# Turned maxima of a softmax attention: one transfer from SyncE in place of six from ScalarE, and six exponential buffers in place of four

## The diff under test

The maxima are stored with the head's place in its group of four first and the group second, and are turned as two tiles of 12 heads by 125 tokens into one of 12 by 250. One transfer, issued by SyncE after its store of `hxl`, puts them into `qT`. `pT` has a slot for each of the six pairs, and an exponential waits for the value products of three groups ago, not two.

```diff
--- before.py
+++ after.py
@@ -1475,9 +1475,9 @@
         qT = c.sb("qT", [128, 2, GROUPS, S])
         kT = c.sb("kT", [128, 2, GROUPS, S])
         v = c.sb("v", [128, 2, 2, HEADS, HPB])
-        top = c.sb("top", [128, 2, 2, HEADS])
-        topT = c.sb("topT", [2 * HEADS, 2, TR])
-        pT = c.sb("pT", [128, 4, 2, 2, S])
+        top = c.sb("top", [128, 2, 2, 4, GROUPS])
+        topT = c.sb("topT", [HEADS, 2, S])
+        pT = c.sb("pT", [128, PAIRS, 2, 2, S])
         oT = c.sb("oT", [128, 2, GROUPS, S])
         inv_sum = c.sb("inv_sum", [128, 2, HEADS])
         att = c.sb("att", [128, 2, D + 1])
@@ -1494,7 +1494,6 @@
         ps_o = c.ps("ps_o", [128, 2, 256])
         ps_c = c.ps("ps_c", [128, 512])
         ps_n = ps_c[:].rearrange("p (t d) -> p t d", t=2)
-        TOP_DMAS = 2 * GROUPS
 
         loaded = c.sem("loaded")
         ones_ready = c.sem("ones_ready")
@@ -1546,9 +1545,6 @@
         def group(r, g):
             return r.b * GROUPS + g
 
-        def slot(r, p):
-            return (p + 2 * r.u) % 4
-
         def place(p, e):
             return p // 2, HPB * ((2 * p + e) % 4)
 
@@ -1568,6 +1564,10 @@
                     sp.wait_ge(xl_ready, a.b + 1)
                     sp.sem_inc(passed, 1)
                     sp.dma_start(io["hxl"][a.b], ax[0:TR, a.u]).then_inc(ax_stored[a.u], 16)
+                if b1 is not None:
+                    sp.wait_ge(topT_ready, b1.b + 1)
+                    sp.sem_inc(passed, 1)
+                    sp.dma_start(qT[HD:128:HPB, b1.u], topT[:, b1.u]).then_inc(top_in[b1.u], 16)
                 if b3 is not None:
                     sp.wait_ge(ax_stored[b3.u], b3.k * 16 + 32)
                     sp.sem_inc(passed, 1)
@@ -1607,7 +1607,7 @@
                 if turned is not None:
                     r, p = turned
                     if p == 0:
-                        pe.wait_ge(top_in[r.u], r.k * (16 * TOP_DMAS) + 32 * TOP_DMAS)
+                        pe.wait_ge(top_in[r.u], r.k * 16 + 32)
                     pe.wait_ge(p_done, number(r, p) + 1)
                 for i in range(2):
                     if forward is not None:
@@ -1669,13 +1669,15 @@
                 for j in range(2):
                     for i in range(4):
                         last = nc.tensor.matmul(ps_o[HPB * i:HPB * i + HPB, (g + r.u) % 2, 0:S], v[0:TR, r.u, j, 4 * g + i, :],
-                                                pT[0:TR, slot(r, 2 * g + i // 2), i % 2, j, :], start=(j == 0), stop=(j == 1))
+                                                pT[0:TR, 2 * g + i // 2, i % 2, j, :], start=(j == 0), stop=(j == 1))
                 last.then_inc(pv_done, 1)
 
             def turn_top(r):
                 pe.wait_ge(top_done, number(r, PAIRS) + 1)
-                nc.tensor.transpose(ps_o[0:2 * HEADS, 0, 0:TR], top[0:TR, r.u].rearrange("p t h -> p (t h)"), ident)\
-                    .then_inc(topT_ps, 1)
+                for t in range(2):
+                    last = nc.tensor.transpose(ps_o[0:HEADS, 0, t * TR:t * TR + TR],
+                                               top[0:TR, r.u, t].rearrange("p i g -> p (i g)"), ident)
+                last.then_inc(topT_ps, 1)
 
             def turn_back(r, t):
                 if t == 0:
@@ -1771,14 +1773,14 @@
             for u in range(2):
                 act.sem_inc(ax_stored[u], 16)
                 act.sem_inc(stored[u], 48)
-                act.sem_inc(top_in[u], 16 * TOP_DMAS)
+                act.sem_inc(top_in[u], 16)
             act.wait_ge(loaded, 80)
             act.wait_ge(ones_ready, 5)
 
             def exponential(r, p):
                 act.wait_ge(scoresT_ps, number(r, p) + (2 * PAIRS + 1))
-                act.wait_ge(pv_done, group(r, p // 2) + 5)
-                nc.scalar.activation(pT[0:TR, slot(r, p)], ps_t[0:TR, :, :, 0:S], ACT.Exp).then_inc(p_done, 1)
+                act.wait_ge(pv_done, group(r, p // 2) + 4)
+                nc.scalar.activation(pT[0:TR, p], ps_t[0:TR, :, :, 0:S], ACT.Exp).then_inc(p_done, 1)
 
             def read_z(r):
                 act.wait_ge(z_ps, r.b + 2)
@@ -1807,14 +1809,8 @@
 
             def read_top(r):
                 act.wait_ge(topT_ps, r.b + 1)
-                act.wait_ge(top_in[r.u], r.k * (16 * TOP_DMAS) + 16 * TOP_DMAS)
-                nc.scalar.activation(topT[:, r.u], ps_o[0:2 * HEADS, 0, 0:TR], ACT.Copy).then_inc(topT_ready, 1)
-                act.wait_ge(topT_ready, r.b + 1)
-                act.sem_inc(passed, 1)
-                for t in range(2):
-                    for g in range(GROUPS):
-                        at = t * HEADS + 4 * g
-                        act.dma_start(qT[HD:128:HPB, r.u, g, t * TR:t * TR + TR], topT[at:at + 4, r.u]).then_inc(top_in[r.u], 16)
+                act.wait_ge(top_in[r.u], r.k * 16 + 16)
+                nc.scalar.activation(topT[:, r.u], ps_o[0:HEADS, 0, 0:S], ACT.Copy).then_inc(topT_ready, 1)
 
             def read_att(r):
                 act.wait_ge(attT_ps, r.b + 1)
@@ -1891,7 +1887,7 @@
 
             def row_top(r, p):
                 dve.wait_ge(scores_ps, number(r, p) + 1)
-                nc.vector.tensor_reduce(top[0:TR, r.u, :, 2 * p:2 * p + 2].rearrange("p t h -> p h t"),
+                nc.vector.tensor_reduce(top[0:TR, r.u, :, 2 * (p % 2):2 * (p % 2) + 2, p // 2].rearrange("p t h -> p h t"),
                                         ps_s[0:TR, :, :, 0:S], AX.X, ALU.max, negate=True).then_inc(top_done, 1)
 
             def stage_a(r, s):
```

## The computation

```python
def _L0_ffn_ref(x, ln1_g, ln1_b, qkv_w, proj_w, proj_b, ln2_g, ln2_b, gate_w, gate_b, ...):
    B, S, D = x.shape                    # 32, 250, 192
    hd = D // HEADS                      # HEADS = 12
    h = _ln(x, ln1_g, ln1_b)
    qkv = (h @ qkv_w).reshape(B, S, 3, HEADS, hd).transpose(2, 0, 3, 1, 4)
    q, k, v = (qkv[0], qkv[1], qkv[2])
    att = jax.nn.softmax(jnp.einsum('bhqd,bhkd->bhqk', q, k) * hd ** (-0.5), axis=-1)
    o = jnp.einsum('bhqk,bhkd->bhqd', att, v).transpose(0, 2, 1, 3).reshape(B, S, D)
    x = x + o @ proj_w + proj_b
    h2 = _ln(x, ln2_g, ln2_b).reshape(B * S, D)
    logits = h2 @ gate_w + gate_b
    ...
```

## Where the time went without the edit

| what | before |
|---|---|
| time, median of 3 | 5443.35 us (5443.04 to 5455.36) |
| the profiled execution, its span | 5445.3 us, 5443.5 us |
| exponentials of the stage, first to last start | 2041.1 to 2894.8 us |
| 2100 to 2800 us: TensorE, VectorE, ScalarE busy | 589.2, 390.0, 319.4 us of 700 |
| 2100 to 2800 us: granted TensorE clock | 0.90 |
| 2100 to 2800 us: share of the DMA engines | 0.18 |

### Its profile

The page is one execution under the profiler, slowest core; times in us unless marked ns, Lnnn a source line. Parts: engine busy times, 40 slices in busy tenths (PEclk is TensorE's granted clock), DMA queues, the critical chain, the costliest instruction groups (busy, mean ns, idle before and its releaser), DMA issues. The chain is left out here.

```text
span 5443.5 us, 83475 instructions
## 1 busy us (share of the span) xinstructions
PE 3901.3 (72%) x24647; PEld 2815.6 (52%) x24648; DVE 2762.3 (51%) x5780; ACT 1865.2 (34%) x3654; POOL 668.9 (12%) x666
## 2 busy tenths in 40 slices
PE   3997888678888348888883039999699995008950
PEld 2665555423333225555552039999588884007950
DVE  3666888879999655555552002222244444501222
ACT  1112222178888324444441025555111110004530
POOL 1000000000000000000000640000223230040014
PEclk9996555555555559888886569999799997558985
DMA  3111111010111121111113321111111112121124
GB/s 121 45 45 35 35 35 35 28 34 30 30 35 30 55 71 50 57 57 57 57 49 100 83 69 50 50 51 49 43 46 47 46 47 97 8 72 52 50 77 133
DMA packets 316548, 293.67 MB, mean 54 GB/s; under 512 B 149565, under 2 KB 286089, under 8 KB 314954
## 3 DMA queue, kind: packets, MB, share of 16 engines
q1 hardware_dynamic: 272202, 236.15, 15.0%
q0 software_dynamic: 36864, 37.31, 2.6%
q10 hardware_dynamic: 7424, 19.51, 1.0%
HBM read 156.73 MB, written 135.33 MB: 54 GB/s over the span
## 5 line engine op out<-in xcount | busy, mean ns | idle before, releaser
L2305 DVE COPY experts_w1s<-weights_w 128x1158 f32 x202 | 154.6, 765 | 626.0 <-ACT experts_gT L2275 423.0
L2238 PE MATMUL experts_ps_o<-weights_w,experts_gT 128*128 x2424 | 447.6, 335 | 0.0
L2275 ACT ACTIVATE experts_gT<-experts_ps_h,experts_w1s 128x128 f32<-128x128 f32 x1212 | 335.3, 375 | 288.6 <-PE experts_ps_h L2229 288.6
L2268 ACT ACTIVATE experts_xT<-experts_ps_x,weights_gb 128x128 f32<-128x128 f32 x404 | 163.3, 454 | 749.8 <-PE experts_ps_x L2215 749.8
L2214 PE MATMUL experts_ps_x<-kept_ident,experts_x 128*128 128x128 f32 x202 | 57.6, 285 | 498.2 <-DMA experts_x<-slotted 496.1
L1894 DVE TENSOR_REDUCE fattn_top<-fattn_ps_s 125x4 f32<-125x1000 f32 x192 | 230.5, 1200 | 337.3 <-PE fattn_ps_s L1617 337.2
L2238 PEld LDWEIGHTS experts_ps_o<-weights_w,experts_gT 128*128 128x128 f32 x2424 | 388.3, 190 | 24.4
L2310 DVE TENSOR_TENSOR experts_out<-experts_ps_o,weights_b 128x192 f32<-128x192 f32 x202 | 72.3, 358 | 549.2 <-PE experts_ps_o L2238 549.2
L1781 ACT ACTIVATE fattn_pT<-fattn_ps_t 125x1000 f32<-125x1000 f32 x192 | 193.1, 1006 | 388.6 <-issue 156.3
L1617 PE MATMUL fattn_ps_s<-fattn_kT,fattn_qT 32*125 32x250 f32 x1536 | 243.3, 439 | 101.4 <-ACT fattn_pT L1781 89.4
L2479 PE MATMUL mem_ps_o<-mem_vo,mem_sT 125*125 125x192 f32 x1536 | 315.0, 341 | 0.0
(11 more groups left out here) (379 smaller groups left out, 8347.2 us busy)
## 6 DMA issues: line engine op xcount, KB each, us to landing
experts_x<-slotted SPq DMA_DIRECT2D x202, 96.0 KB, 1.9
slot_out<-experts_out SPq DMA_DIRECT2D x202, 96.0 KB, 1.6
slotted<-tok_zeros ACTq DMA_DIRECT2D x12, 1056.0 KB, 15.2
qk<-quant_qk SPq DMA_DIRECT2D x32, 375.0 KB
isoft_qk<-qk SPq DMA_DIRECT2D x32, 375.0 KB
hxl<-fattn_ax SPq DMA_DIRECT2D x32, 375.0 KB
fattn_cx<-hxl SPq DMA_DIRECT2D x32, 375.0 KB
weights_w<-in_w SPq DMA_DIRECT2D x16, 579.0 KB, 12.3
```

The source lines that it names most:

```text
L2238: last = nc.tensor.matmul(ps_o[:, r.u, 0:D], gT[:, r.u, i, :], w2[:, bass.ds(e, 1), i, :].squeeze(1), start=(i == 0), stop=(i == HC - 1))
L2275: last = nc.scalar.activation(gT[:, r.u, i, :], ps_h[:, r.u, i % 2, at:at + SLOTS], ACT.Gelu, bias=w1s[:, r.u, W1_BIAS + i:W1_BIAS + i + 1])
```

## On the chip

The edit saved 3.0% of the run time.

The changed kernel takes 5283.19 us (median of 4, 5279.68 to 5288.20) against 5443.19 us before, a ratio of 0.9703 with a 95% interval of 0.9686 to 0.972: 160 us less. The forecast was 5300 us, between 5265 and 5345 us.

The account below looks back on a forecast made before the run. TensorE was taken to set the attention stage's pace, held up by ScalarE's six issues. 2.9 us of waiting plus 1.6 us of slow clock, about 4.5 us a turn, times 32 is 144 us off: 5300 us, between 5265 and 5345.

Parts of the forecast that it names:

- The main cause: Attention stage: ScalarE spends 4.85 us issuing six transfers, so the exponential of slot 3 starts after about 5.0 us idle.
- 2.9 us of waiting a turn: TensorE's wait for the PSUM buffer that slot 3's exponential frees, ahead of the next scores; 2.9 us a turn goes.
- 1.6 us a turn for a clock that falls after this wait: Scores and projections after TensorE's wait run slow as the granted clock has fallen; about 1.6 us a turn goes.
- The step that failed: With four slots, slot 3's exponential also waits for value products, so moving the issues alone would not do; six slots needed.
- the term for small waits: Some small waits for ScalarE go; VectorE's reductions and normalisations, nearer to TensorE's pace, should give back as much.
- The way to a slower kernel: Transfer queues behind SyncE's hxl store, lands some 12 us after issue; stall over 5 us a turn, about 5460 us; slower: 0.02.

## Looking back

### Why the prediction was right, and where a step missed

- The main cause is ScalarE's time for six DMA issues, 4.85 us a turn of the attention stage, which held back one exponential and with it TensorE. One transfer from SyncE with the four exponential buffers kept took 5304.7 us, 142 us below the kernel before beside it; six buffers with the six transfers kept took off only 12 us. The full change took off 160 us, from 5443.2 to 5283.2 us.
- The forecast counted 2.9 us of waiting a turn for that exponential. It was right: TensorE's waits for exponentials over the stage went from 89.4 to 1.4 us.
- It also counted 1.6 us a turn for a clock that falls after this wait. Shown: in the kernel before, with the wait filled by 22 transpositions that nothing reads and the exponential as late as ever, the granted clock stayed at 1.00. The four projections that follow went from 2.04 to 1.11 us, a full turn of the stage from 27.3 to 25.7 us, and the kernel took 5382.6 us against 5435.3 us. In the kernel before the clock is 1.00 ahead of the wait and in the first half microsecond behind it, and 0.50 from 2413 to 2415 us. The Trainium skill (TensorE: Matmul & The Clock Gate, HAM oscillation) tells of such a loop, where a wait in each pass makes TensorE begin the next one cold; the trace agrees in that the clock falls to 0.50 behind the wait, but here the first scores behind it still ran at 1.00.
- Together the two terms make 4.5 us a turn and 144 us, and the transfer alone, without the buffers, took off 4.3 us a full turn (27.3 to 23.0 us) and 142 us. So the sum forecast what the transfer is worth.
- The step that failed said that taking the issues off ScalarE alone would not do, as the late exponential would then wait for value products, which free its buffer. With the transfer alone it does wait, 2.28 us, but that wait is not on the path: TensorE has its own transpositions to do in that time, and the exponential ends 0.05 us before the next scores start. The trace of the kernel before had the rows to see it: value products to 2408.0 us, transpositions to 2409.2 us, and an exponential takes 1.0 us. The step did not enter the sum, as the change makes both edits, so the number did not suffer from it.
- The other miss was the term for small waits, set to nothing because VectorE was to give back as much as ScalarE's waits cost. With the transfer alone the kernel is 20 to 25 us slower than with six buffers as well, 0.4 us in a full turn (23.0 against 22.6 us) and the rest mostly at the ends of the stage. VectorE gave nothing back that shows: TensorE's waits for its reductions were 3.4 us in 22 turns before and 3.1 us after. That is most of the difference between 5300 and 5283 us.
- The way to a slower kernel was a transfer of the maxima that queues behind SyncE's 375 KB store and lands some 12 us after its issue. It did not come about: the scores that need the transfer start 6.7 us after its issue and do not wait. But it is near. With SyncE's transfer put behind the 375 KB load of `cx`, TensorE waited 2.87 us for it and the kernel took 5386.8 us; with the transfer issued by ScalarE just after that load, 0.76 us and 5329.5 us; with the load held until ScalarE's transfer had landed, 5277.4 us and no wait. The position ahead of the load in SyncE's program carries some 110 us of the gain (a ratio of 0.9703 in place of 0.9912).

### What to carry to other kernels

DMA issues sit in the instruction stream of the engine that makes them: count them between two pieces of work that another engine waits for, and merge them by choosing a layout that one transfer can describe. A wait on TensorE is to be priced with the slow matmuls behind it: here the one transfer, which took away 2.9 us of waiting, shortened a full turn by 4.3 us. And before a wait is called a limit, look what the waiting engine's consumer has still to do in that time; a small transfer that another engine will need goes ahead of large ones.

### What the runs showed of the hardware

An 11.7 KB transfer between two places of the on-chip memory took about 5 us to land with a 375 KB store issued 0.8 us ahead of it, and 7.5 and 9.3 us with a 375 KB load issued in between as well: 7.5 us from ScalarE's queue, 9.3 us on the same queue as that load. So a queue of its own did not free it of the load. Packets of the kernel with ScalarE's transfer beside that load, in the 4 us from its issue and in the 3.4 us that follow (queue, packets, MB, share of 16 engines):

```profile
q1 hardware_dynamic: 79, 0.24, 32.0%
...
q1 hardware_dynamic: 134, 0.40, 29.2%
q10 hardware_dynamic: 16, 0.01, 1.1%
```

SyncE's queue moved 79 packets in those 4 us, and ScalarE's none of its 16. With the load held back and only the store ahead, ScalarE's 16 packets also came only 3.6 us after the issue, behind some 100 of SyncE's. The Trainium skill (DMA: Bandwidth & Descriptors, Queues, rings and completion order) says that a DMA engine takes turns between the queues that have work, packet by packet. If the profile's packets are those of this rule, the 16 would be expected among the first 79, and the measurement differs; where they waited stays open.

The Trainium skill (DMA: Bandwidth & Descriptors, Issuing engines are not separate DMA queues) has it that issuing from several engines saves only the time on the sequencer. The runs agree: from either engine, ahead of the load, the time is the same (ratios of 0.971 and 0.9703). That time on the sequencer was what the change was about: ScalarE's six issues took 4.85 us in one turn, with a median of 0.52 us and a longest of 2.3 us over the stage, and one issue in their place takes 0.54 us.
